# One pipeline over both directions of a selective scan layer

## The chip, the cores and the metric

The kernel runs on 1 core of one Trainium2 chip. It is one program that holds eight layers of a small network one behind the other. The metric is the device time of one execution in microseconds, the median over several runs. The core has five engines with a queue of instructions each: PE (TensorE, matmuls), DVE (VectorE), ACT (ScalarE), POOL (GpSimd) and SP (SyncE), which here only issues DMAs. They are tied together by semaphores.

## The reference, cut to what matters

The layer concerned is a bidirectional Mamba block. x is 8 sequences of 512 times 256 (D_INNER is 512, the state has 16 values). Each direction computes:

```
xi, z = split(x @ in_w.T)
u = silu(causal_conv(xi) + conv_b)
dt, Bm, Cm = split(u @ xproj_w.T)
delta = softplus(dt @ dt_w.T + dt_b);  A = -exp(Alog)
h[t] = exp(delta*A) * h[t-1] + delta*Bm*u        (the selective scan)
y[t] = sum_n h[t]*Cm + u*Dp
out = (y * silu(z)) @ out_w.T + x
```

The backward direction does the same with weights of its own on the sequence turned round in time, and its output is turned back. Both outputs, side by side, are multiplied by proj_w, and proj_b is added. As this is a sum over the two halves of proj_w, the forward half can be kept in DRAM and the backward half added to it.

## The kernel before, in words

`mamba_layer` (L1946) calls `mamba_direction` (L1390) twice, first with the forward weights (tiles named fw_...), then with the backward ones (bw_...). Each call allocates its tiles and semaphores, runs one block in which all five engines have their own instruction streams, and ends with SP clearing all of the call's semaphores (L67 to L72). No engine gets into the next block before the last one has left this one.

Within a call the work is 8 rows (one sequence each) of 32 steps. The 512 inner channels are 4 chunks of 128 partitions; a step s works on chunk s // 8 and two of the 16 state values. Per step:

- ACT makes dA = exp(delta*A) (`decay`, L1674), two steps ahead; PE spreads B over the partitions into PSUM (`spread_b`, L1517), one step ahead; DVE multiplies it by du (`drive`, L1884, the instruction of L1889) and scans (`scan`, L1892, the instruction of L1897) into G.
- SP has loaded the C values of the step (L1489, 512 KB, a ring of 4; a load waits until POOL has finished the step four back); POOL multiplies G by them (L1828); PE adds up over the state in PSUM (`add_up`, L1525), two steps behind, beginning each chunk with the skip matrix, the identity times Dp.

A row also has a head and a tail. The **head** prepares a row: normalise (ACT, L1657), turn it (PE, L187) and copy it to xT (L1688), input projection (`inner`, L1540), taps and convolution (ACT L1697, POOL L1782), silu, xproj (L1560), dt (L1569), the softplus in pieces (ACT; DVE L1853; POOL `log1p` L1803; DVE L1857 for delta), du (POOL L1809) and the gate z (`gate`, L1549, silu L1738). The **tail** finishes it: y times the gate (DVE L1864), output matrix (`project_out`, L1579), plus x (L1871), projection (`project`, L1594), then bias or the forward half (L1879 and L1882), and a DMA to DRAM (`store`, L1502). In the backward call `fetch` (L1498) first brings the forward half.

Heads and tails are spread over the steps by tables written by hand (PE_AT, ACT_AT, DVE_AT, POOL_AT, L1408 to L1412). In row b every engine runs, between the steps' own instructions, the head of row b + 1 and the tail of row b - 1:

```
for s in range(STEPS):
    ...
    if not last: head(b + 1, 1 - p, s)
    if not first: tail(b - 1, s, last)
```

So only the head of a direction's row 0 (L1639 to L1644 on PE) and the tail of its row 7 (L1648 to L1651) run by themselves. The rows come unrolled from `rows_in_order` (L2375): row 0 has no tail slot, row 7 no head slot.

Weights are loaded by SP at the call's start (L1468 to L1477): six DMAs counted by `loaded`, four or five by `late_loaded`. PE waits for `loaded` ahead of its first `inner` and for `late_loaded` ahead of its first xproj; ACT, POOL and DVE wait for `loaded` too. ACT then makes A = -exp(Alog) (L1669, L1670) and POOL the four skip matrices (L1841).

## Time and profile before

| | us |
|---|---|
| median of 3 runs (6499.0 to 6505.93) | 6502.66 |
| the profiled execution, its device time | 6506.52 |
| its span in the trace | 6504.7 |
| PE busy (mean granted clock 0.834 of full) | 4417.0 |
| DVE busy | 4622.2 |
| ACT busy | 2879.1 |
| POOL busy | 2882.5 |

The busy times are sums over all eight layers. The layer here lies between 1906 and 4058 us of the span. Times in the trace are microseconds from the span's start; PEclk is the granted TensorE clock as a share of 2.4 GHz. In brackets behind an instruction stands how long its engine was idle before it and what ended that.

### The profile page before, as it was taken

What the parts mean: (1) busy time and instruction counts of PE and PEld (TensorE: products, weight loads), DVE (VectorE), ACT (ScalarE), POOL (GpSimd) and SP (SyncE); (2) the same over time, 40 slices, a digit from 0 to 9 for tenths busy, and PEclk for the clock granted to TensorE, in tenths of its full rate; (3) what the DMA queues carried; (4) which work ended last, traced back from release to release, by engine and by line L of the source; (5) the groups of instructions that cost most, each with busy time, mean ns of one, the idle gap of its engine ahead of it and who ended that gap; (6) DMA issues with size and microseconds to landing.
All of it is one profiled execution on the core that took longest, in us unless ns stands there. A gap on an engine that the chain in (4) does not pass through costs nothing. (4 is left out here: it accounts for less than half of the span.)

```text
span 6504.7 us, 68293 instructions
## 1 busy us (share of the span) xinstructions
PE 4417.0 (68%) x19724; PEld 2308.9 (35%) x19724; DVE 4622.2 (71%) x10426; ACT 2879.1 (44%) x5655; POOL 2882.5 (44%) x2088
## 2 busy tenths in 40 slices
PE   4300000898847988886888986399388887488884
PEld 2200000555523333332333332266143433244443
DVE  6699998554167999994999998522666765655556
ACT  3222221113426666654666663244144443177780
POOL 0289897002337878875888875111311110000000
PEclk7655555998868999998999999599688888699996
DMA  0200000002523444442444443323322220244430
GB/s 31 78 0 0 1 0 15 0 0 58 157 83 117 139 146 140 139 146 78 143 144 148 146 146 133 103 74 91 93 70 68 84 62 17 39 72 66 71 50 33
DMA packets 288203, 517.41 MB, mean 80 GB/s; under 512 B 36815, under 2 KB 197262, under 8 KB 287598
## 3 DMA queue, kind: packets, MB, share of 16 engines
q1 hardware_dynamic: 262510, 467.06, 24.5%
q0 software_dynamic: 12288, 33.57, 1.6%
q10 hardware_dynamic: 13056, 12.59, 0.6%
q8 instruction: 163, 2.67, 0.2%
q14 instruction: 186, 1.52, 0.1%
HBM read 428.82 MB, written 84.28 MB: 79 GB/s over the span
## 5 line engine op out<-in xcount | busy, mean ns | idle before, releaser
L1828 POOL TENSOR_TENSOR fw_G<-fw_G,fw_Cs 128x1024 f32<-128x1024 f32 x256 | 611.4, 2392 | 194.1 <-DVE fw_G L1897 192.7
L1828 POOL TENSOR_TENSOR bw_G<-bw_G,bw_Cs 128x1024 f32<-128x1024 f32 x256 | 611.2, 2391 | 194.2 <-DVE bw_G L1897 192.8
L1897 DVE TENSOR_TENSOR_SCAN bw_G<-bw_dA,bw_B 128x1024 f32<-128x1024 f32 x256 | 584.8, 2284 | 32.6 <-ACT bw_dA L1680 6.6
L1897 DVE TENSOR_TENSOR_SCAN fw_G<-fw_dA,fw_B 128x1024 f32<-128x1024 f32 x256 | 584.8, 2284 | 31.6 <-ACT fw_dA L1680 6.1
L1532 PE MATMUL bw_py<-bw_G,ident 128*128 128x512 f32 x1024 | 492.4, 604 | 6.7 <-POOL bw_G L1828 5.5
L1532 PE MATMUL fw_py<-fw_G,ident 128*128 128x512 f32 x1024 | 492.3, 604 | 6.1 <-POOL fw_G L1828 4.8
L3237 DVE CUSTOM_DVE_ANT_0 causal_prob<-causal_far,causal_pscore 128x384 f32<-128x384 f32 (+3 forms) x512 | 243.5, 486 | 283.5 <-PE causal_pscore L3000 281.6
L480 PE MATMUL scan_pk<-ident,qkv 64*128 64x64 f32 x384 | 51.9, 317 | 543.0 <-ACT scan_kqv L508 510.0
L525 ACT ACTIVATE scan_seen<-scan_states 128x1024 f32<-128x1024 f32 x128 | 131.1, 1024 | 617.5 <-DVE scan_states L637 470.7
L1680 ACT ACTIVATE bw_dA<-bw_delta,bw_A 128x511 f32<-128x511 f32 x512 | 334.9, 717 | 154.5 <-DVE bw_G L1897 154.0
L1680 ACT ACTIVATE fw_dA<-fw_delta,fw_A 128x511 f32<-128x511 f32 x512 | 334.9, 717 | 153.5 <-DVE fw_G L1897 152.9
L2762 ACT ACTIVATE lsh_prob<-lsh_pscore,lsh_top 128x512 f32<-128x512 f32 x256 | 175.9, 687 | 457.9 <-DVE lsh_top L2841 457.1
L3137 ACT ACTIVATE causal_prob<-causal_prob,causal_top 128x384 f32<-128x384 f32 (+3 forms) x512 | 286.6, 560 | 165.0 <-DVE causal_top L3237 162.4
L2840 DVE TENSOR_REDUCE lsh_top<-lsh_pscore 128x1 f32<-128x512 f32 x256 | 176.2, 688 | 245.1 <-PE lsh_pscore L2682 244.5
L580 POOL TENSOR_TENSOR tmp<-scan_seen,scan_kqv 128x1024 f32<-128x1024 f32 x128 | 300.7, 2349 | 48.8 <-ACT scan_seen L525 42.4
L584 POOL TENSOR_TENSOR tmp<-tmp 128x512 f32<-128x512 f32 (+2 forms) x384 | 304.1, 792 | 30.1
L2576 POOL TENSOR_TENSOR lsh_tied<-lsh_same,lsh_later 128x512 bf16<-128x512 bf16 x64 | 79.0, 1234 | 527.7 <-DVE lsh_same L2826 527.1
L1889 DVE TENSOR_TENSOR fw_B<-fw_B,fw_du 128x1024 f32<-128x1024 f32 x256 | 309.0, 1207 | 4.0 <-PE fw_B L1522 2.6
L1889 DVE TENSOR_TENSOR bw_B<-bw_B,bw_du 128x1024 f32<-128x1024 f32 x256 | 309.0, 1207 | 2.4 <-POOL bw_du L1809 1.4
L3007 PE MATMUL causal_pturn<-ident,causal_prob 128*128 128x128 f32 x1280 | 238.6, 286 | 59.6 <-ACT causal_probT L3145 54.9
L1532 PEld LDWEIGHTS bw_py<-bw_G,ident 128*128 128x128 f32 x1024 | 195.3, 193 | 188.7 <-issue 141.6
L1532 PEld LDWEIGHTS fw_py<-fw_G,ident 128*128 128x128 f32 x1024 | 195.3, 192 | 187.6 <-issue 141.4
(527 smaller groups left out, 11256.0 us busy)
## 6 DMA issues: line engine op xcount, KB each, us to landing
fw_Cs<-c_rows SPq DMA_DIRECT2D x256, 512.0 KB, 3.6
bw_Cs<-c_rows SPq DMA_DIRECT2D x256, 512.0 KB, 3.6
lsh_stack<-lsh_query_parts SPq DMA_DIRECT2D x256, 128.0 KB, 3.0
causal_stack<-qk_parts SPq DMA_DIRECT2D x256, 128.0 KB, 7.0
lsh_others<-lsh_angles SPq DMA_DIRECT2D x64, 256.0 KB, 4.0
sorted_x<-scan_blank SPq DMA_DIRECT2D x2, 6144.0 KB, 28.8
moe_xs<-sorted_x SPq DMA_DIRECT2D x48, 256.0 KB, 3.3
moe_sorted_y<-moe_ys ACTq DMA_DIRECT2D x48, 256.0 KB, 3.7
```

The costliest lines, as they stand in the source:

```text
L580: chain.link(pool.tensor_tensor(times_q[:, :, :, :], seen[:, n % 2 * G:(n % 2 + 1) * G, :, :], kqv[:, h % 2, tokens, 1, :].unsqueeze(2).br ...
L584: chain.link(pool.tensor_tensor(times_q[:, :, :, 0:width], times_q[:, :, :, 0:width], times_q[:, :, :, width:2 * width], ALU.add))
L1532: done = pe.matmul(py[:, c % 2, :], core.ident[:, :], G[:, s % REUSE, i, :], start=False, stop=q == NQ - 1 and i == Q - 1)
L1680: done = act.activation(dA[:, s % RING, i, 1:], delta[:, p, c, 1:], ACT.Exp, scale=A[:, c, Q * q + i:Q * q + i + 1])
L1828: pool.tensor_tensor(G[:, s % REUSE, :, :], G[:, s % REUSE, :, :], Cs[:, s % RING, :, :], ALU.mult).then_inc(hc_ready, 1)
L1889: dve.tensor_tensor(B[:, s % 2, :, :], B[:, s % 2, :, :], du[:, p, c, :].unsqueeze(1).broadcast_to([P, Q, SEQ]), ALU.mult).then_inc(g_read ...
L1897: dve.tensor_tensor_scan(flat(G[:, s % REUSE, :, :]), flat(dA[:, s % RING, :, :]), flat(B[:, s % 2, :, :]), 0.0, ALU.mult, ALU.add).then_i ...
L2762: act.activation(prob[:, n % 4, :], pscore[:, n % 2, :], ACT.Exp, bias=top[:, n % 4, 1:2], scale=SCALE, accum_out=total[:, p, i, h:h + 1]) ...
L2840: chain.link(dve.reduce_max(top[:, n % 4, 0:1], pscore[:, n % 2, :], AX.X))
L3007: last = pe.transpose(pturn[:, n % 2, j, :], prob[:, n % 4, j * P:(j + 1) * P], core.ident[:, :])
L3137: act.activation(part, part, ACT.Exp, bias=top[:, n % 4:n % 4 + 1], scale=-1.0, accum_out=total[:, 0, i, h:h + 1]).then_inc(s.exp_ready, 1)
L3237: dve.tensor_tensor_reduce(out=prob[:, n % 4, 0:width], in0=far[:, h, SEQ - width:], in1=pscore[:, n % 2, 0:width], scale=1.0, scalar=LARG ...
```

## The change

`mamba_direction` becomes `both_scans`, called once with both weight sets. One block runs 16 rows (`PASSES`); row b belongs to direction `side(b)` = b // 8, takes sequence b % 8, and is turned in time if it is of the second direction. Rows 0 and 15 are the first and the last; all others have a head and a tail slot. Small weights (A, cw, vec, xproj_w, proj, skip) get a slot for each direction; the second direction's are loaded by SP after row 0's C loads. POOL makes the second skip matrices and ACT the second A at the end of row 2. The input projection in_w, dt_w and the output matrix out_w have one slot: SP reloads in_w and dt_w after the last C load of row 6, once z_ready and dt_ready say that row 7's head has read them, and out_w at step 20 of row 8, once row 7's tail has. At the start in_w and dt_w are loaded first, and PE waits for them alone (`in_loaded`) ahead of `inner`.

```diff
-def mamba_direction(core, name, flipped, c_dram, part_dram, w, proj_dram, bias_dram=None):
-    adds = bias_dram is None
+def both_scans(core, c_dram, part_dram, sides, proj_drams, bias_dram):
...
+    DIRS = len(sides)
+    PASSES = DIRS * BATCH
...
-        in_w, xproj_w, dt_w = sb("in_w", [P, KC, 2 * CI * P]), sb("xproj_w", [P, CI, XD]), sb("dt_w", [R, CI * P])
-        out_w, proj = sb("out_w", [P, CI, DIM]), sb("proj", [P, KC, DIM])
+        in_w, xproj_w, dt_w = sb("in_w", [P, KC, 2 * CI * P]), sb("xproj_w", [P, DIRS, CI, XD]), sb("dt_w", [R, CI * P])
+        out_w, proj = sb("out_w", [P, CI, DIM]), sb("proj", [P, DIRS, KC, DIM])
...
-        LOADS, LATE_LOADS = 16 * 6, 16 * (4 if adds else 5)
-
-        def time(ap):
-
-            return ap[:, ::-1] if flipped else ap
+        LOADS, LATE_LOADS, IN_LOADS = 16 * 5, 16 * 2, 16 * 2
+        AT_OTHER = 2
+
+        def side(b):
+
+            return b // BATCH
+
+        def time(b, ap):
+
+            return ap[:, ::-1] if side(b) else ap
+
+        def passes_in_order(row):
+
+            for b in range(PASSES):
+                row(b, b % 2, first=b == 0, last=b == PASSES - 1, more=b < PASSES - 2)
...
+            def load_weights(d):
+                w = sides[d]
+                for dst, src in ((A, w["Alog"]), (cw, w["conv_w"])):
+                    sp.dma_start(dst[:, d, :, :], src.rearrange("(k p) n -> p k n", p=P)).then_inc(loaded[d], 16)
+                with nc.allow_non_contiguous_dma(reason="short vectors"):
+                    for i, n in enumerate(("conv_b", "dt_b", "Dp")):
+                        sp.dma_start(vec[:, d, i, :], w[n].rearrange("(k p) -> p k", p=P)).then_inc(loaded[d], 16)
+                for dst, src in ((xproj_w, w["xproj_w"]), (proj, proj_drams[d])):
+                    sp.dma_start(dst[:, d, :, :], src.rearrange("(k p) n -> p k n", p=P)).then_inc(late_loaded[d], 16)
+
+            def load_in(d):
+                wait_from(sp, z_ready, CI * BATCH * d)
+                sp.dma_start(in_w[:, :, :], sides[d]["in_w"].rearrange("(k p) n -> p k n", p=P)).then_inc(in_loaded, 16)
+                wait_from(sp, dt_ready, CI * BATCH * d)
+                sp.dma_start(dt_w[:, :], sides[d]["dt_w"]).then_inc(in_loaded, 16)
+
+            def load_out(d):
+                wait_from(sp, out_ready, KC * BATCH * d)
+                sp.dma_start(out_w[:, :, :], sides[d]["out_w"].rearrange("(k p) n -> p k n", p=P)).then_inc(out_loaded, 16)
+
+            load_in(0)
+            load_weights(0)
+            load_out(0)
+            sp.dma_start(bias[:, :], row_of(bias_dram).broadcast_to([P, DIM])).then_inc(bias_loaded, 16)
...
-                    if s == 18 and b + 1 < BATCH:
+                    if s == 18 and b + 1 < PASSES:
                         store_c(b + 1)
-                    if s == 6 and adds and b > 0:
+                    if s == 6 and b > BATCH:
                         fetch(b - 1)
                     if s == 26 and b > 0:
                         store(b - 1)
+                    if s == STEPS - 1 and b == BATCH - 2:
+                        load_in(1)
+                    if s == 20 and b == BATCH:
+                        load_out(1)
...
-            for b in range(BATCH):
+            for b in range(PASSES):
                 row(b)
+                if b == 0:
+                    load_weights(1)
...
             def inner(b, p, c):
+                if b % BATCH == 0 and c == 0:
+                    pe.wait_ge(in_loaded, IN_LOADS * (side(b) + 1))
...
             def xproj(b, p, half):
+                if b % BATCH == 0 and half == 0:
+                    pe.wait_ge(late_loaded[side(b)], LATE_LOADS)
...
                 if at == 0:
+                    pe.wait_ge(out_loaded, 16 * (side(b) + 1))
                     pe.wait_ge(y_ready, CI * (b + 1))
...
-                if s == PE_AT["xi"][0]:
-                    pe.wait_ge(loaded, LOADS)
-                if s == PE_AT["xd"][0]:
-                    pe.wait_ge(late_loaded, LATE_LOADS)
                 head(0, 0, s)
-            pe.wait_ge(consts, 3 + CI)
+            pe.wait_ge(consts, 3)
...
+            def negative_exp(d):
+                act.wait_ge(loaded[d], LOADS)
+                chain.link(act.activation(A[:, d, :, :], A[:, d, :, :], ACT.Exp))
+                chain.link(act.activation(A[:, d, :, :], A[:, d, :, :], ACT.Copy, scale=-1.0))
+
+            negative_exp(0)
...
+                if b == AT_OTHER:
+                    negative_exp(1)
                 chain.restart()
...
+                if b == AT_OTHER:
+                    spread_skip(1)
...
-                    if not adds:
+                    if side(b) == 0:
...
                     else:
-                        dve.wait_ge(fetched, 16 * b + 16)
+                        dve.wait_ge(fetched, 16 * (b - BATCH + 1))
...
-    mamba_direction(core, "fw", False, c_rows[0], part, fw, proj_w[0:DIM, :], proj_b)
-    mamba_direction(core, "bw", True, c_rows[1], part, bw, proj_w[DIM:2 * DIM, :])
+    both_scans(core, c_rows, part, (fw, bw), (proj_w[0:DIM, :], proj_w[DIM:2 * DIM, :]), proj_b)
```

## Rows read from the trace of the kernel before

**Rows 1.** Page, costliest groups: group xcount | busy, mean ns | idle before, releaser

```profile
L1897 DVE TENSOR_TENSOR_SCAN bw_G<-bw_dA,bw_B 128x1024 f32<-128x1024 f32 x256 | 584.8, 2284 | 32.6 <-ACT bw_dA L1680 6.6
```

**Rows 2.** Windows of the layer: length; busy of PE, PEld, DVE, ACT, POOL; PEclk; DMA

```profile
1984.40:2109.20 124.80, 100.89 (x242) 40.02 (x243) 118.25 (x69) 82.46 (x115) 97.61 (x50) 0.93 0.38 130
2109.20:2846.20 737.00, 656.14 (x1729) 282.16 (x1728) 716.13 (x445) 478.50 (x663) 608.15 (x307) 0.98 0.41 142
2109.20:2231.20 122.00, 109.20 (x289) 46.95 (x288) 118.81 (x74) 80.06 (x112) 102.00 (x52) 0.99 0.41 143
2231.20:2355.50 124.30, 110.18 (x289) 47.51 (x288) 120.47 (x74) 80.04 (x112) 99.95 (x52) 0.97 0.40 140
2846.20:2961.40 115.20, 86.48 (x230) 35.71 (x229) 112.03 (x71) 39.52 (x61) 75.51 (x33) 1.00 0.40 137
2961.40:2979.40 18.00, 13.80 (x39) 6.72 (x37) 3.49 (x6) 0.00 (x0) 2.34 (x1) 1.00 0.00 1
2979.40:2985.40 6.00, 0.00 (x0) 0.00 (x0) 0.00 (x0) 0.00 (x0) 0.00 (x0) 0.65 0.22 89
2985.40:3058.60 73.20, 38.88 (x68) 15.63 (x68) 5.84 (x4) 41.36 (x53) 34.95 (x27) 0.69 0.20 59
3058.60:3181.80 123.20, 99.33 (x242) 39.32 (x243) 118.44 (x69) 82.39 (x115) 97.49 (x50) 0.94 0.38 132
3181.80:3919.20 737.40, 656.02 (x1729) 281.97 (x1728) 716.36 (x445) 478.57 (x664) 608.11 (x307) 0.98 0.43 146
3919.20:4034.40 115.20, 86.47 (x230) 35.72 (x229) 112.02 (x71) 39.49 (x61) 75.49 (x33) 1.00 0.42 142
```

**Rows 3.** Waits of DVE, 1985 to 4034: total us, times, longest

```profile
DVE fw_G L1897 <- ACT fw_dA L1680: 6.1, 3, 5.1
...
DVE fw_B L1889 <- PE fw_B L1522: 2.6, 5, 1.7
```

**Rows 4.** Timeline of DVE: last forward scan, first backward one: start, us

```profile
2959.15 2.29 DVE L1897 TENSOR_TENSOR_SCAN fw_G<-fw_dA,fw_B 128x1024 f32<-128x1024 f32 x1
...
3047.53 2.29 DVE L1857 SCALAR_TENSOR_TENSOR bw_delta<-bw_du,bw_delta 128x2048 f32<-128x2048 f32 x1 [6.62 <-POOL bw_delta L1803]
...
3058.58 2.29 DVE L1897 TENSOR_TENSOR_SCAN bw_G<-bw_dA,bw_B 128x1024 f32<-128x1024 f32 x1 [6.14 <-ACT bw_dA L1680]
```

**Rows 5.** Timeline at the block boundary

```profile
2979.14 0.32 SPq L1504 DMA_DIRECT2D part<-tmp  x1
2985.41 0.11 POOL L1832 MEMSET bw_dA<- 128x8 f32 x1 [21.56 <-POOLq L68]
```

**Rows 6.** DMA issues of the backward start: count, KB, median us to landing

```profile
bw_in_w<-in_bw_in_w SPq DMA_DIRECT2D x1, 1024.0 KB, 5.2
...
bw_xproj_w<-in_bw_xproj_w SPq DMA_DIRECT2D x1, 224.0 KB, 4.5
```

**Rows 7.** Timeline of SP's queue in the forward start

```profile
1909.62 3.04 SPq L1474 DMA_DIRECT2D fw_xproj_w<-in_fw_xproj_w  x1
```

**Rows 8.** Timelines around the beginnings of rows 1 and 7

```profile
2113.73 1.89 PE L1546 MATMUL fw_pw<-fw_xT,fw_in_w 128*128 128x512 f32 x4
...
2828.28 1.88 PE L1557 MATMUL fw_pw<-fw_xT,fw_in_w 128*128 128x512 f32 x4
...
2836.80 0.32 SPq L1489 DMA_DIRECT2D fw_Cs<-c_rows  x1
...
2848.55 2.37 POOL L1828 TENSOR_TENSOR fw_G<-fw_G,fw_Cs 128x1024 f32<-128x1024 f32 x1
```

**Rows 9.** L1857's instructions: duration ns min/median/max, first and last start

```profile
L1857 DVE SCALAR_TENSOR_TENSOR bw_delta<-bw_du,bw_delta x8: 2293/2903/4497, 3047.5 to 3897.0; 128x2048 f32<-128x2048 f32 x8
```

**Rows 10.** Timelines: A and skip at the backward start, POOL in row 1

```profile
2992.19 0.26 ACT L1669 ACTIVATE bw_A<-bw_alog 128x64 f32<-128x64 f32 x1 [4.62 <-DMA bw_vec<-in_bw_Dp]
...
2993.61 1.48 POOL L1841 TENSOR_TENSOR bw_skip<-ident,bw_vec 128x128 f32<-128x128 f32 x4
...
2115.14 2.36 POOL L1828 TENSOR_TENSOR fw_G<-fw_G,fw_Cs 128x1024 f32<-128x1024 f32 x1 [1.17 <-DVE fw_G L1897]
```

More of the change, by code:

```diff
@@ L1387, in row_stats @@
     dve.sem_inc(ready, 1)
-def mamba_direction(core, name, flipped, c_dram, part_dram, w, proj_dram, bias_dram=None):
-    adds = bias_dram is None
+def both_scans(core, c_dram, part_dram, sides, proj_drams, bias_dram):
     nc = core.nc
+    name = "scans"
+    w = sides[0]
+    DIRS = len(sides)
+    PASSES = DIRS * BATCH
     CI = w["Alog"].shape[0] // P
@@ L1440, in mamba_direction @@
         pw = ps("pw", [P, 2, SEQ])
-        loaded, late_loaded, consts = sem("loaded"), sem("late_loaded"), sem("consts")
+        consts = sem("consts")
+        loaded, late_loaded = [sem(f"loaded{d}") for d in range(DIRS)], [sem(f"late_loaded{d}") for d in range(DIRS)]
         names = ("pick_half conv_part xn_ready turned xT_ready x_ready xi_ready tap_ready conv_ready u_ready z_ready z_read sz_ready xd_ready xd_copied xd_read "
@@ L1529, in add_up @@
                     wait_from(pe, y_ready, CI * b + c - 1)
-                    pe.matmul(py[:, c % 2, :], skip[:, c, :], u[:, b % 2, c, :], start=True, stop=False)
+                    if b % BATCH == 0 and c == 0:
+                        pe.wait_ge(consts, 3 + CI * (side(b) + 1))
+                    pe.matmul(py[:, c % 2, :], skip[:, side(b), c, :], u[:, b % 2, c, :], start=True, stop=False)
                 for i in range(Q):
@@ L1564, in xproj @@
                 for c in range(CI // 2 * half, CI // 2 * (half + 1)):
-                    last = pe.matmul(pw[0:XD, 0, :], xproj_w[:, c, :], u[:, p, c, :], start=c == 0, stop=c == CI - 1)
+                    last = pe.matmul(pw[0:XD, 0, :], xproj_w[:, side(b), c, :], u[:, p, c, :], start=c == 0, stop=c == CI - 1)
                 if half == 1:
@@ L1600, in project @@
                     for k in range(KC):
-                        done = pe.matmul(pw[:, bank, j % 2 * DIM:(j % 2 + 1) * DIM], cat[:, k, j * P:(j + 1) * P], proj[:, k, :],
+                        done = pe.matmul(pw[:, bank, j % 2 * DIM:(j % 2 + 1) * DIM], cat[:, k, j * P:(j + 1) * P], proj[:, side(b), k, :],
                                          start=k == 0, stop=k == KC - 1)
@@ L1679, in decay @@
                 for i in range(Q):
-                    done = act.activation(dA[:, s % RING, i, 1:], delta[:, p, c, 1:], ACT.Exp, scale=A[:, c, Q * q + i:Q * q + i + 1])
+                    done = act.activation(dA[:, s % RING, i, 1:], delta[:, p, c, 1:], ACT.Exp, scale=A[:, side(b), c, Q * q + i:Q * q + i + 1])
                 done.then_inc(dA_ready, 1)
@@ L1687, in head @@
                     for k in range(KC):
-                        last = act.activation(time(xT[:, p, k, :]), pw[:, k, :], ACT.Copy)
+                        last = act.activation(time(b, xT[:, p, k, :]), pw[:, k, :], ACT.Copy)
                     last.then_inc(xT_ready, 1)
@@ L1745, in tail @@
                 for k in range(KC):
-                    last = act.activation(cat[:, k, :], time(xT[:, p, k, :]), ACT.Copy)
+                    last = act.activation(cat[:, k, :], time(b, xT[:, p, k, :]), ACT.Copy)
                 last.then_inc(x_ready, 1)
@@ L1768, in _ @@
                 decay(0, 0, s)
-            rows_in_order(row)
-            tail(BATCH - 1, (BATCH - 1) % 2, True)
+            passes_in_order(row)
+            tail(PASSES - 1, (PASSES - 1) % 2, True)
         @block.gpsimd
@@ L1876, in tail @@
                     own = y[:, 2 * half:2 * half + 2, :]
-                    if not adds:
+                    if side(b) == 0:
+                        if b == 0 and half == 0:
+                            dve.wait_ge(bias_loaded, 16)
                         wait_from(dve, stored, 16 * b)
```

90 lines of the change are left out of this document (38 added, 52 removed).

## The prediction, made before the changed kernel ran

> **What bounds the kernel now.** I read the page first. Over the whole span no engine is full, so its averages decide nothing here. Among the costliest groups stands the scan on the vector engine (L1897, 2284 ns) [rows 1], once per step, 32 steps to a row and 8 rows to a direction.
>
> Then I cut the layer into windows at the first scan of chosen rows [rows 2]. A middle row takes 122.0 us, or 124.3 us in some cases, and DVE is busy 118.8 to 120.5 us of it: the vector engine sets the pace. The list of its waits [rows 3] confirms it. In the forward direction's eight rows together it waited 2.6 us for PE's B and 6.1 us for ACT's dA, and 5.1 us of the latter in one wait, at the start. PE has 109 us of work in such a row, POOL 102, ACT 80.
>
> Between the directions the picture turns over. The last forward scan starts at 2959.15 and takes 2.29 us; the first backward scan starts at 3058.58 [rows 4]. For 97.1 us there is no scan. This is one critical path in three pieces: the last row's tail (18.0 us, DVE busy 3.5), store, semaphore clearing and the block boundary (6.0 us, nothing busy), and the backward direction's first head (73.2 us, DVE busy 5.8) [rows 2]. The head is a sequence over ACT, PE and POOL, which DVE's timeline shows as waits of 6.6 and 6.1 us [rows 4]. The boundary shows in the timeline [rows 5]: the part store is issued at 2979.14, and the next block's first memset comes at 2985.41.
>
> **What the change removes.** With 16 rows in one pipeline, row 7 is followed by row 8 at the ordinary distance. The scan of row 8's step 0 comes one step after the scan of row 7's step 31. So the gap of 3058.58 - 2961.44 = 97.1 us goes whole. The tail of row 7 is done inside row 8, and the head of row 8 inside row 7; both exist as code slots that every middle row already runs. The layer's own start and end stay: they are the forward head and the backward tail, with the same instructions.
>
> **What it adds to row 7.** That row now carries a head. Without one it took 115.2 us (the window from 2846.2) [rows 2]. With head and tail, twelve middle rows took 737.0 + 737.4 = 1474.4 us [rows 2], a mean of 122.9. The price is 122.9 - 115.2 = 7.7 us, between 6.8 (a short row) and 9.1 (a long one). **Row 8** had a head and no tail, and a slow start: 123.2 us. As a middle row it takes 122.9, so -0.3, between -1.2 and +1.1. The tail adds DVE work there, but the start of a direction, where the first scans wait for dA and PE runs at the lower clock (PEclk 0.94), is gone.
>
> The sum: -97.1 + 7.7 - 0.3 = -89.7 us.
>
> **The moved and added loads.** *Input projection and dt matrix.* They are issued behind row 6's last C load. Gates of row 7's head are their last readers: the L1557 matmuls at 2828.28 last 1.88 us, so the wait on z_ready is over by 2830.2. The last C load of the row goes out at about 2833.2 (a load is released when POOL finishes the step four back, 3.5 us apart; the next is at 2836.80 [rows 8]). In_w then goes out near 2833.6 and lands 5.2 us later [rows 6], at about 2839. The first reader is inner of row 8, in step 1 of row 7. In row 1, the first such matmul starts at 2113.73, which is 4.5 us after the row's beginning at 2109.2 [rows 2, 8]; in row 7 that would be 2850.7. Slack: 11 us. Behind these on SP's queue stands the C load of row 7's step 0. It is issued at 2836.80 now and POOL uses it at 2848.55 [rows 8]: even 5.2 us later on the wire it is in time. Cost 0, upper bound the whole landing, 5.2 us, if PE had to wait. *Output matrix*: issued at step 20 of row 8, needed by row 8's tail in row 9, more than half a row later; 0. *Seven small and middle loads after row 0.* On SP they take 0.5 us each, but xproj_w's issue held the queue for 3.04 us in the forward start [rows 7]: about 6 us by the upper bound. The C load behind them is due 3.5 us after the one in front, so it leaves 2.5 us late; its cover is the same 11 us of lead. Should that cover be gone, POOL stands for up to 3 us once. xproj_w lands in 4.5 us [rows 6]; its reader is eight rows away. *POOL's skip matrices and ACT's A* move from the head to the end of row 2: 1.48 us and 2 x 0.26 us [rows 10]. POOL has 1.17 us idle in one early step of each row [rows 10] and more in the next, so the lateness is worked off within two steps; ACT has 40 us idle in a row. Cost 0, at most 1.5 us. *Part rows*: row 7's store now leaves at step 26 of row 8 and the next row's fetch at step 6 of row 9, twelve steps behind it; DVE needs that fetch at step 22, so it costs 0 too. The extra waits on PE (in_loaded, out_loaded, late_loaded, consts) stand in front of the head's or tail's first matmul, with the B spread of the next step queued behind them and DVE waiting for that. They are all satisfied by then. Against that, some weight waits of PE, DVE and ACT in the forward start are gone; they were over before ACT needed them, so 0. I take 0 for all of this and keep +5 for the range.
>
> **Long and short rows.** The two values 122.0 and 124.3 are worth understanding, because the merged pipeline draws them afresh. L1857 (delta) takes 2.29 us at the pipeline's start, where POOL is idle, 2.9 us in the median and up to 4.5 us [rows 9]. The row differs by the phase at which it meets POOL, and the long row, from 2231.2, has the lower PEclk (0.97 against 0.99 in the row before it) [rows 2]: a short fall of the clock makes PE late and shifts the meeting. 1474.4 us is 12 x 122.0 plus 4.5 times 2.3, so about a third of the rows are long. Over 14 middle rows I expect some five; two or eight are possible, which is -7 or +7 us.
>
> The Trainium skill has a rule for that meeting (SBUF - State Buffer, "Two separate sides"): VectorE and GpSimd share one port pair as an exclusive lock, and a vector instruction with two SBUF inputs waits until a running GpSimd instruction has ended. The trace agrees: 4.5 - 2.3 = 2.2 us extra is just below one L1828 (2.37 us) [rows 8]. Were every merged row caught by the lock, it would be the second rival below.
>
> **Number and reference.** The sum is made against the profiled execution: 6506.52 us (span 6504.7), which is 3.9 us above the median of 6502.66. 6506.5 - 89.7 = 6416.8; on the median, 6413.
>
> **Rivals.**
>
> 1. *Seam stalls* (chance 0.07). In_w would be late for inner of row 8, and the C loads would starve behind the weight bursts. For it: PE executes in order, and DVE takes B from it 3.5 us later at the most. Against: 11 us of slack. Priced at one exposed in_w landing, 5.2, plus one exposed xproj-like block of 6 us: 6413 + 11 = 6424.
>
> 2. *Every row long* (0.04). All 14 middle rows at 124.3 instead of 122.9: +19.6, so 6433. Against it: the rows of both directions vary in the same way, and the seam is only one place.
>
> 3. *The head doesn't overlap* (0.02). If something in row 7 held up the head of row 8, such as SP's wait in front of in_w, only tail and boundary would be saved: 18.0 + 6.0, about 6480. Against it: the wait is satisfied 3 us before SP comes to it.
>
> 4. *Slower than before* (0.02): the TensorE clock. The gap is the one long stretch in which PE rests (PEclk 0.65 and 0.69). If without it the clock fell to its lower level, 1.2 GHz, for whole rows, PE's 109 us of work would become up to 218 and PE would be the bound: about +95 us a row. From one such row on the gain is gone; two give 6413 + 190 = 6603. Against it: six rows in succession keep 0.98 [rows 2], and nothing there falls with time.
>
> **How the numbers follow.** The forecast has 0.82; 0.03 is for what I haven't seen, mostly other layers or the layer's start moving by some us. The range is 6403 to 6428: below, seven us fewer through short rows and three of run spread (6499.0 to 6505.93); above, seven for long rows, five for exposed loads and three of spread; it takes in the first rival. A measurement can tell some 0.2% (13 us) from no change. All cases but the fourth and a share of the unseen lie far beyond that on the fast side: faster 0.97, same 0.01, slower 0.02.
>
> **What would show it.** In the changed profile: one name for the scans; the first scan of row 8 follows the last of row 7 by 3.5 us; row 7 takes 122 to 124 us; in_w's second load lands before PE's first inner of row 8; DVE's largest wait in the layer after its start is under 2 us; from the first scan's start to the last one's end it takes 4034.4 - 1984.4 - 90 = 1960 us [rows 2]. It would be wrong if DVE shows a wait near the seam, if POOL waits for a C load behind the weights, if PEclk in the second half is under 0.97, or if layers outside have changed length.

## The result, and the profile after

The changed kernel takes **6416.39 us** in the median of 4 runs (6411.47 to 6422.96), beside 6501.26 (6499.0 to 6505.93, 4 runs) for the kernel before: 84.9 us less, a ratio of 0.987 (0.9854 to 0.9885). The forecast was 6413 in a range of 6403 to 6428. The profiled execution took 6411.47 us, its span is 6409.7.

Windows of the changed kernel, cut as in [rows 2]: length; busy time and count of PE, PEld, DVE, ACT and POOL; PEclk; DMA share; GB/s. They are the first head, row 0, rows 1 to 6, row 7, row 8, rows 9 to 14, row 15, and the last tail.

```profile
1902.60:1982.30 79.70, 38.07 (x67) 15.74 (x68) 36.19 (x95) 42.56 (x54) 35.15 (x27) 0.65 0.19 56
1982.30:2106.50 124.20, 100.37 (x238) 39.90 (x243) 118.17 (x70) 82.52 (x116) 97.59 (x50) 0.93 0.40 135
2106.50:2843.30 736.80, 652.97 (x1697) 282.11 (x1728) 716.22 (x445) 480.87 (x669) 609.13 (x311) 0.98 0.43 143
2843.30:2965.60 122.30, 107.17 (x283) 46.04 (x288) 118.78 (x75) 80.17 (x112) 101.97 (x52) 1.00 0.42 142
2965.60:3089.90 124.30, 109.86 (x284) 47.48 (x288) 120.39 (x75) 80.04 (x112) 99.94 (x52) 0.97 0.44 144
3089.90:3826.60 736.70, 654.06 (x1697) 282.80 (x1728) 716.14 (x444) 478.21 (x663) 607.57 (x307) 0.98 0.44 146
3826.60:3942.20 115.60, 86.17 (x227) 35.84 (x229) 112.04 (x71) 39.59 (x61) 75.47 (x33) 1.00 0.44 142
3942.20:3966.20 24.00, 13.39 (x38) 6.59 (x36) 3.48 (x6) 0.00 (x0) 2.34 (x1) 0.90 0.13 44
```

The three windows of [rows 2] between the last forward row and the first backward one are gone. In their place row 7 (from 2843.3) and row 8 (from 2965.6) are two middle rows like any other, with DVE busy 118.8 and 120.4 us. Row 7 was 115.2 us long and is 122.3; row 8 was 123.2 and is 124.3.

DVE's timeline at the seam: start, duration, instruction. The first scan of row 8 is the one at 2965.57.

```profile
2962.03 2.29 DVE L1947 TENSOR_TENSOR_SCAN scans_G<-scans_dA,scans_B 128x1024 f32<-128x1024 f32 x1
2964.23 1.21 DVE L1939 TENSOR_TENSOR scans_B<-scans_B,scans_du 128x1024 f32<-128x1024 f32 x1
2965.57 2.29 DVE L1947 TENSOR_TENSOR_SCAN scans_G<-scans_dA,scans_B 128x1024 f32<-128x1024 f32 x1
```

In [rows 4] 99.43 us lay between the starts of these two scans; now it is 3.54, one ordinary step. Between the end of one and the start of the other lay 97.1 us; now it is 1.25 us, in which DVE makes the product with B (L1939), as in every step. That 1.25 us is part of row 7's new length.

DVE's waits in the changed kernel, 1985 to 3945 (behind the first scan, which waited 4.6 us for ACT's dA): what it waited for, us in total, times, longest.

```profile
DVE scans_sz L1912 <- PE scans_py L1569: 2.9, 6, 0.5
DVE scans_B L1939 <- PE scans_B L1557: 2.6, 6, 1.4
DVE scans_G L1947 <- DVE scans_B L1939: 1.9, 4, 0.5
```

Over sixteen rows the longest wait is 1.4 us, and it lies in row 0. Around the seam, from 2840 to 2980, DVE waited 0.5 us in all. Where did the time come from? The layer, from its first DMA to the next layer's first, took 2152.3 us (1906.28 to 4058.60) and takes 2063.6 (1902.58 to 3966.21): 88.7 less. What lies outside the layer, whose code is the same, makes the rest of the 95.0 us between the two profiled spans: 4352.4 us before, 4346.1 after.

SP's queue at the seam and then behind row 0 (an excerpt; the other loads of that burst are left out), in the changed kernel:

```profile
2830.30 0.32 SPq L1516 DMA_DIRECT2D scans_Cs<-c_rows  x1
2830.66 0.43 SPq L1493 DMA_DIRECT2D scans_in_w<-in_bw_in_w  x1
2831.14 0.46 SPq L1495 DMA_DIRECT2D scans_dt_w<-in_bw_dt_w  x1
...
2093.51 0.32 SPq L1516 DMA_DIRECT2D scans_Cs<-c_rows  x1
2095.99 1.37 SPq L1487 DMA_DIRECT2D scans_vec<-in_bw_Dp  x1
2098.59 0.39 SPq L1516 DMA_DIRECT2D scans_Cs<-c_rows  x1
```

in_w was issued straight behind row 6's last C load, at 2830.66, and needed 6.2 us to land; dt_w, which PE waits for together with it, went out at 2831.14 and landed 7.5 us later, so both were there by 2838.6. The first reader on PE:

```profile
2847.76 1.96 PE L1585 MATMUL scans_pw<-scans_xT,scans_in_w 128*128 128x512 f32 x4
```

That leaves 10.9 us for in_w, and 9.1 us for the pair on which PE waits. Behind row 0 the burst of seven loads kept SP for 4.7 us (2093.83 to 2098.59), and its C load went out 5.1 us after the one in front instead of 3.5. POOL did not notice: in the layer it waited for no DMA, only for DVE's scans and for itself.

### The profile page after: what moved, and what is told of

The parts are those of the page before. It is cut to its first block and busy times, and to the rows that moved or that the text cites. A ratio compares the mean times of both kernels' runs of the same rounds, so it can differ in the third digit from the quotient of the medians.

```text
span 6409.7 us, 68065 instructions
## 1 busy us (share of the span) xinstructions
PE 4367.8 (68%) x19525; PEld 2304.8 (36%) x19724; DVE 4620.8 (72%) x10426; ACT 2876.4 (45%) x5656; POOL 2872.1 (45%) x2084
## 3 DMA queue, kind: packets, MB, share of 16 engines
q8 instruction: 163, 2.67, 0.2%
## 5 line engine op out<-in xcount | busy, mean ns | idle before, releaser
L1871 POOL TENSOR_TENSOR scans_G<-scans_G,scans_Cs 128x1024 f32<-128x1024 f32 x512 | 1223.5, 2394 | 361.1 <-DVE scans_G L1947 358.0
L1947 DVE TENSOR_TENSOR_SCAN scans_G<-scans_dA,scans_B 128x1024 f32<-128x1024 f32 x512 | 1169.0, 2283 | 56.9 <-ACT scans_dA L1721 4.6
L1569 PE MATMUL scans_py<-scans_G,ident 128*128 128x512 f32 x2048 | 985.6, 604 | 8.1 <-POOL scans_G L1871 5.4
L1721 ACT ACTIVATE scans_dA<-scans_delta,scans_A 128x511 f32<-128x511 f32 x1024 | 669.5, 717 | 255.1 <-DVE scans_G L1947 253.7
L1939 DVE TENSOR_TENSOR scans_B<-scans_B,scans_du 128x1024 f32<-128x1024 f32 x512 | 617.5, 1206 | 4.2 <-PE scans_B L1557 2.6
L1569 PEld LDWEIGHTS scans_py<-scans_G,ident 128*128 128x128 f32 x2048 | 390.8, 192 | 369.7 <-issue 283.2
L1557 PE MATMUL scans_B<-scans_parts,scans_pick 128*128 128x512 bf16 x940 | 292.2, 386 | 229.1 <-DVE scans_G L1947 223.2
L1557 PEld LDWEIGHTS scans_B<-scans_parts,scans_pick 128*128 128x128 bf16 x1024 | 80.3, 98 | 552.0 <-DVE scans_G L1947 398.7
L626 DVE TENSOR_TENSOR scan_prod<-scan_states,scan_kqv 128x256 f32<-128x256 f32 x512 | 190.0, 411 | 57.3 <-ACT scan_prod L519 57.0
L3189 ACT ACTIVATE causal_probT<-causal_pturn 128x384 f32<-128x384 f32 (+3 forms) x512 | 215.7, 422 | 0.7 <-PE causal_pturn L3051 0.7
```

The source lines that it names most:

```text
L1557: last = pe.matmul(B[:, s % 2, i, :], pick[:, Q * (s % NQ) + i, :], parts[:, p, :], start=True, stop=True)
L1569: done = pe.matmul(py[:, c % 2, :], core.ident[:, :], G[:, s % REUSE, i, :], start=False, stop=q == NQ - 1 and i == Q - 1)
L1721: done = act.activation(dA[:, s % RING, i, 1:], delta[:, p, c, 1:], ACT.Exp, scale=A[:, side(b), c, Q * q + i:Q * q + i + 1])
L1871: pool.tensor_tensor(G[:, s % REUSE, :, :], G[:, s % REUSE, :, :], Cs[:, s % RING, :, :], ALU.mult).then_inc(hc_ready, 1)
L1939: dve.tensor_tensor(B[:, s % 2, :, :], B[:, s % 2, :, :], du[:, p, c, :].unsqueeze(1).broadcast_to([P, Q, SEQ]), ALU.mult).then_inc(g_read ...
L1947: dve.tensor_tensor_scan(flat(G[:, s % REUSE, :, :]), flat(dA[:, s % RING, :, :]), flat(B[:, s % 2, :, :]), 0.0, ALU.mult, ALU.add).then_i ...
```

## Why five rows are longer

Of the 14 middle rows nine take 121.9 to 122.4 us and five 124.3 to 124.6, row 8 among them. The prediction had seen the two kinds and expected about five. What makes them is visible in row 8. PE's timeline of the changed kernel, steps 23 to 25 (what it waited for in brackets; L1569 adds up y, L1596 is the gate, L1557 spreads B):

```profile
3051.14 1.03 PE L1557 MATMUL scans_B<-scans_parts,scans_pick 128*128 128x512 bf16 x2 [3.81 <-DVE scans_G L1947]
3051.97 3.62 PE L1569 MATMUL scans_py<-scans_G,ident 128*128 128x512 f32 x4
3055.39 2.73 PE L1596 MATMUL scans_pw<-scans_xT,scans_in_w 128*128 128x512 f32 x4
3058.38 1.88 PE L1569 MATMUL scans_py<-scans_G,ident 128*128 128x512 f32 x4
3060.10 1.88 PE L1596 MATMUL scans_pw<-scans_xT,scans_in_w 128*128 128x512 f32 x4
```

and DVE's in the same stretch:

```profile
3059.95 2.29 DVE L1947 TENSOR_TENSOR_SCAN scans_G<-scans_dA,scans_B 128x1024 f32<-128x1024 f32 x1
3062.45 1.23 DVE L1939 TENSOR_TENSOR scans_B<-scans_B,scans_du 128x1024 f32<-128x1024 f32 x1 [0.21 <-PE scans_B L1557]
3064.77 2.28 DVE L1947 TENSOR_TENSOR_SCAN scans_G<-scans_dA,scans_B 128x1024 f32<-128x1024 f32 x1
3068.08 4.16 DVE L1905 SCALAR_TENSOR_TENSOR scans_delta<-scans_du,scans_delta 128x2048 f32<-128x2048 f32 x1
3072.16 2.27 DVE L1947 TENSOR_TENSOR_SCAN scans_G<-scans_dA,scans_B 128x1024 f32<-128x1024 f32 x1
```

PE had rested for 3.81 us, waiting for a scan. The granted clock is down behind that (0.69 from 3048 to 3054, 0.62 from 3054 to 3058; the lower of the two levels is 1.2 GHz). The four add-up matmuls of one step take 3.62 us and those of the next 1.88; the gate takes 2.73 and then 1.88. The second gate block follows in the very next step, so PE has no slack in which to catch up, and B comes late. The intervals of three steps show the price. Scan to scan they are 3.70, 4.82 and 7.39 us here, where a short row has 3.54, 3.92 and 6.13: 0.16 + 0.90 + 1.26 = 2.3 us, the whole difference between the kinds. The last term, the largest, is no wait of DVE: delta (L1905) started later and took 4.16 us instead of 2.9.

PE rests for 3.8 us (4.2 in row 12) at this place in all 14 middle rows. What sets the long rows apart is what the clock does then. Read in windows of 2 us, it is at its lower level for 6.8 us in each of the five long rows, for 3.4 us in seven of the short ones, and in the two others, rows 1 and 7, it doesn't fall at all. The same split, without exception, stands in the profile of the kernel before and in that of e0. Why the same rest is followed by one or the other is open.

Why delta takes longer is seen beside POOL's products. First row 8, then row 7, a short one:

```profile
3065.43 4.66 POOL L1871 TENSOR_TENSOR scans_G<-scans_G,scans_Cs 128x1024 f32<-128x1024 f32 x2
...
2945.05 2.90 DVE L1905 SCALAR_TENSOR_TENSOR scans_delta<-scans_du,scans_delta 128x2048 f32<-128x2048 f32 x1
...
2943.45 9.13 POOL L1871 TENSOR_TENSOR scans_G<-scans_G,scans_Cs 128x1024 f32<-128x1024 f32 x3
```

In row 7 delta starts 1.6 us into the first of these products and meets only its rear. In row 8 it starts 2.65 us behind the first one's start, so it has missed that one and is 0.3 us into the second, which ends at 3070.09; delta ends 2.15 us behind that.

## The experiments

The kernel before took 6505.12 us (6494.23 to 6517.23, 9 runs) beside the first four, 6507.60 (6494.77 to 6512.48, 9) beside the next four and 6491.06 (6478.62 to 6501.15, 15) beside the last two. Edits are of the changed kernel if nothing else is said.

**The changed kernel once more (e0_again)**, with no edit.

> The changed kernel once more, unedited, for a tighter time. Theory: inside the layer the change is worth 88.7 us (2152.3 to 2063.6 us from the layer's first instruction to the next layer's first DMA); what the two profiled executions differ by beyond that, 3.6 us ahead of the layer and 2.6 us behind it, is variation of layers that the change doesn't touch. Then the medians differ by 83 to 92 us, and a second profile has the layer at 2062 to 2066 us. Rival: the merged pipeline also changes what follows; then the part behind the layer is again 2 to 3 us shorter than in the kernel before.

6422.81 us (6403.52 to 6430.33), ratio 0.9875 (0.9856 to 0.9893): 82.3 us less than before, within the first result's interval. That is just under the 83 to 92 us expected. Four of its 14 middle rows were long. Its layer took 2064.9 us, inside the 2062 to 2066 expected, and outside the layer 4336.8 us, 9.3 less than in the first profile. The outside of the layer varies far more than the layer does: behind it lie 2431.1 us here, 2443.5 in the first profile and 2446.1 in the kernel before, so that part differs by 12 us between two profiles of one kernel, and the rival's 2 to 3 us can't be told from that. This run is called the control below.

**The second direction's head by itself (e1_head_alone).** Merged block, reloaded weights and merged tail stay. Only the head of row 8 no longer runs in row 7's steps but behind them.

```diff
-                    if not last:
+                    if not last and b != BATCH - 1:
                         head(b + 1, 1 - p, s)
...
+                if b == BATCH - 1:
+                    for s in range(STEPS):
+                        head(b + 1, 1 - p, s)
```

(the same on PE, ACT, POOL and DVE, with row 8's first B and dA behind it; normalise and the store of row 8's C values move with it).

> One part undone: the second direction's first head (row 8) is run by itself behind row 7's last step, on all engines; tails still overlap and there is still one block. Theory (three pieces in series): the exposed head comes back, 73.2 us less the 7.7 us that row 7 gets shorter by, plus about 4 us as row 7's last product no longer overlaps: 65 to 72 us above the changed kernel, so about 6484. Rival 1 (the gain is the block boundary and the two layers' start): it would stay within 20 us of the changed kernel. Rival 2 (the pause gives PE its clock back): the rows after the pause would be quicker than those of the changed kernel; theory has them at 122.0 and 124.3 us, as there.

6469.42 us (6457.4 to 6476.14), ratio 0.9946 (0.9927 to 0.9965): 46.6 us slower than the control beside it. Windows of this kernel: row 7, the pause, row 8.

```profile
2845.50:2961.10 115.60, 85.90 (x232) 36.39 (x235) 112.05 (x71) 41.52 (x65) 75.40 (x33) 1.00 0.40 137
2961.10:3023.00 61.90, 36.01 (x63) 13.68 (x62) 5.83 (x4) 37.65 (x45) 27.69 (x20) 0.73 0.10 35
3023.00:3146.10 123.10, 108.85 (x273) 47.01 (x279) 118.92 (x74) 83.53 (x117) 99.61 (x50) 0.95 0.42 141
```

Row 7 is back at 115.6 us and a pause of 61.9 us with 5.8 us of DVE work is back too, so the overlap of the head is what most of the gain is. The size was a miss: I expected the layer to be 65 to 72 us longer, and it is 54.5 longer than in the first profile (2118.1). ACT's normalise and PE's turn needed nothing of row 7 and began beside its last steps, and no weights had to be awaited (before, ACT waited 4.62 us for the last small load [rows 10], ahead of xT). PE's first input projection starts 0.5 us ahead of the pause (2960.60), where it started 8.8 us into the block before (2994.16 behind 2985.4), and its first eight matmuls take 3.67 us instead of 5.69. So the pause is 61.9 us and not 73.2, and 61.9 less the 6.7 that row 7 gets back is 55.2.

The run also tests the rival about the clock. If PE's rest between the directions was worth something to the rows behind, they would be quicker here. Behind the pause they take 123.15, 121.98, 121.98, 124.3, 122.33, 121.98, 124.3 and 115.6 us, no quicker than without it.

**The input projection later (e2_late_in, e4_late_in3).** The load is issued behind row 7's seventh or fourth C load, instead of behind row 6's last.

```diff
-                    if s == STEPS - 1 and b == BATCH - 2:
+                    if s == 6 and b == BATCH - 1:
                         load_in(1)
```

(`s == 3` in e4.)

> The reload of the input projection and the dt matrix is moved from the end of row 6 to step 6 of row 7, the latest place that doesn't lock up. By the trace the load would be issued near 2855.8 and land 5 to 6 us later, at 2861 to 2862, where PE's first inner of row 8 was at 2847.8: PE waits 14 us. Theory: DVE has about 3 us of cover (B is spread one step ahead), so it stalls for 10 to 13 us once and the kernel is 10 to 13 us slower than the changed one; in the changed kernel the load is hidden with over 10 us to spare. Rival (the head's work has slack in its row and catches up): under 4 us slower.

> A smaller dose of e2_late_in: the same reload at step 3 of row 7, a place three steps earlier. In e2 PE waited 14.4 us for the load and row 7 took 138.3 instead of 122.3 us, 16.0 more. Theory (no cover at all, and PE comes back at half clock): the load is issued about 10 us earlier than in e2, PE waits some 4 us, and row 7 takes 4 to 7 us longer than 122.3. Rival (a few microseconds are covered by B being spread a step ahead): under 2 us longer.

e2 takes 6431.63 us (6428.54 to 6440.13), ratio 0.9883 (0.9865 to 0.9901); e4 6426.3 (6405.17 to 6432.78), ratio 0.9879 (0.9864 to 0.9894). In e2 the load leaves at 2858.29, and PE, with the next steps' spreads of B queued behind this block, stands:

```profile
2858.29 0.43 SPq L1493 DMA_DIRECT2D scans_in_w<-in_bw_in_w  x1
2864.80 3.78 PE L1585 MATMUL scans_pw<-scans_xT,scans_in_w 128*128 128x512 f32 x4 [14.38 <-DMA scans_dt_w<-in_bw_dt_w]
```

Row 7 as a window of e2:

```profile
2845.70:2984.00 138.30, 109.80 (x283) 47.26 (x288) 119.04 (x74) 80.30 (x112) 102.14 (x52) 0.94 0.38 134
```

Its DVE work is the same 119 us, the length 138.3 instead of 122.3. A wait of 14.4 us costs 16.0: nothing of it is hidden, and 1.6 come on top; PE wakes at the lower clock (3.78 us for four matmuls that took 1.96), which is about that much. In e4 the wait is 4.1 us and the row 128.2 us long, 5.9 more:

```profile
PE scans_pw L1585 <- DMA scans_dt_w<-in_bw_dt_w: 4.1, 1, 4.1
```

Counted from the row's start, the load leaves 14.2 us later in e4 and 25.2 us later in e2 than in the changed kernel. Less the waits, that puts the latest harmless place 10.1 and 10.8 us behind where the change put it, beside the 9.1 of its own trace, and past that every microsecond is paid, with interest. In the timed runs e2 is 8.8 us above the control of its batch, less than the 15.4 by which its profiled layer is longer. The control's runs alone spread by 27 us, so only the profile prices such a wait, and there only row 7: the whole layer of e4 takes 2065.6 us, 0.7 more than the control's, largely because its first head and its row 0, which the edit doesn't touch, were 4.3 us shorter.

**Delta at the start of DVE's step (e3_delta_first).** If the long rows come from delta meeting POOL's product, it should help to give it another place. The edit moves the head's other long instruction too, L1901 in step 22.

```diff
                 for s in range(STEPS):
+                    if not last:
+                        head(b + 1, 1 - p, s)
                     drive(b, p, s)
...
-                    if not last:
-                        head(b + 1, 1 - p, s)
                     scan(b, s)
```

> Only DVE's order within steps 22 and 27 is changed: the two instructions of the head with two SBUF inputs stand ahead of the product with B, so they start right at the scan's end, when POOL's product starts, and not in its middle. Theory (they wait for POOL's running instruction): both take 2.3 us every time (2.9 and up to 4.5 us for delta in the changed kernel), rows come out at 120.5 to 121.5 us and there are no long rows, 15 x 1 to 2 us = 15 to 35 us faster than the changed kernel; POOL's product then takes up to 2.3 us longer twice a row. Rival (long rows are due to the TensorE clock alone): delta stays at 2.9 and 4.3 us in turn, and the time within 5 us.

6457.85 us (6449.62 to 6459.43), ratio 0.992 (0.9904 to 0.9935): 35 us slower than the control, and 31.5 in the layer. The theory had the direction wrong. Rows 1 and 2 in one window of this kernel, 125.05 us each:

```profile
2107.10:2357.20 250.10, 218.72 (x566) 94.57 (x576) 243.27 (x149) 160.47 (x225) 203.87 (x103) 0.97 0.41 139
```

DVE is busy 121.6 us a row with the same instructions. Two of them have grown. One meeting in the timelines of DVE and POOL:

```profile
2185.91 4.47 DVE L1901 SCALAR_TENSOR_TENSOR scans_e<-scans_delta,scans_e 128x2048 f32<-128x2048 f32 x1
...
2185.88 2.35 POOL L1871 TENSOR_TENSOR scans_G<-scans_G,scans_Cs 128x1024 f32<-128x1024 f32 x1 [1.18 <-DVE scans_G L1947]
```

The scan's end releases POOL's product, and behind the scan DVE now issues L1901. The product starts 0.03 us earlier, and DVE's instruction takes 4.47 us where it takes 2.29 alone: 2185.88 + 2.35 + 2.29 = 2190.52, and it ends at 2190.38. It waited out the whole product. In one row of the 14, row 12, it went the other way round, and the row took 123.0 us instead of 125.1:

```profile
3562.57 2.27 DVE L1901 SCALAR_TENSOR_TENSOR scans_e<-scans_delta,scans_e 128x2048 f32<-128x2048 f32 x1
...
3562.73 4.32 POOL L1871 TENSOR_TENSOR scans_G<-scans_G,scans_Cs 128x1024 f32<-128x1024 f32 x1 [1.53 <-DVE scans_G L1947]
```

Here L1901 began 0.16 us ahead of the product, took 2.27 us, and it was the product that took 4.32 instead of 2.36.

This is the rule of the Trainium skill (SBUF — State Buffer, "SBUF: two separate sides") that the prediction weighed: of two instructions that want the shared port pair, the one that starts first holds it to its end. This trace agrees, in both directions. In the kernel as it was, the `drive` stands between scan and delta, and more than half of the product is over when delta starts.

**Delta one step later (e5_delta28).** `'delta': 28` instead of 27, away from the steps in which PE is late.

> DVE's delta instruction goes from step 27 to step 28, its place within the step unchanged. In e3, where it started at the scan's end, it took 3.7 us in the mean and every row 125 us; in the changed kernel it takes 2.9 us when it meets the rear part of POOL's product. Theory (it waits for whatever POOL instruction runs): POOL is still working off what the log instruction left, so it meets the product of step 27 early, takes 3.5 to 4.2 us, and middle rows take 123.0 to 124.5 us without two kinds. Rival (POOL has caught up and the meeting doesn't matter): 2.3 us, rows of 121.4 us.

6427.9 us (6414.19 to 6433.93), ratio 0.9873 (0.9857 to 0.9889). The two kinds of rows become one: 123.0 to 124.0 us, inside the 123.0 to 124.5 expected. L1905 in this kernel (min/median/max of its duration in ns):

```profile
L1905 DVE SCALAR_TENSOR_TENSOR scans_delta<-scans_du,scans_delta x16: 2293/3972/4000, 1974.1 to 3814.6; 128x2048 f32<-128x2048 f32 x16
```

Delta now meets the product badly in every row instead of in some; in the four rows in which PE is late it takes 3.54 us, in the others 3.97 to 4.00. The layer takes 2065.8 us, so nothing is won. Where delta meets POOL is set by the step, and by how late the row is.

**The gate spread over more steps (e6_z_spread).** If the second gate block right behind the first is what keeps PE from catching up, an idle step between them should end the long rows, with the clock as low as ever.

```diff
-    PE_AT = {..., 'z': (23, 24, 26, 27)}
+    PE_AT = {..., 'z': (23, 25, 27, 29)}
...
-              'z': (24, 25, 27, 28), 'silu_z': 29, 'xn': 22}
+              'z': (24, 26, 28, 30), 'silu_z': 31, 'xn': 22}
```

> The gate's matmuls go from steps 23, 24, 26, 27 to 23, 25, 27, 29 on PE (ACT's reads one step behind, its silu to step 31). In the changed kernel five of fourteen middle rows are long (124.3 us), and in each of them the granted clock is at its lower level for 6.8 us about step 24, just where two gate blocks of 1.9 us stand in neighbouring steps. Theory (PE falls behind there, B comes late, and delta then meets POOL badly): with a step between the blocks PE keeps up, no row is long, 5 x 2.3 = 12 us faster than the changed kernel. Rival (the clock alone decides): as many long rows as before, the same time within 4 us.

6406.23 us (6391.66 to 6412.94), ratio 0.9842 (0.9828 to 0.9856). Windows of this kernel: rows 1 and 2, row 7, row 8, rows 9 to 14.

```profile
2105.80:2349.80 244.00, 218.59 (x577) 93.94 (x576) 237.64 (x149) 160.03 (x224) 204.11 (x103) 0.99 0.41 143
2838.10:2960.50 122.40, 109.37 (x289) 46.79 (x288) 118.88 (x75) 80.14 (x112) 102.07 (x52) 0.99 0.42 145
2960.50:3082.40 121.90, 107.84 (x289) 46.21 (x288) 118.76 (x74) 80.08 (x112) 101.90 (x52) 1.00 0.44 146
3082.40:3814.80 732.40, 657.92 (x1729) 282.76 (x1728) 712.95 (x445) 478.57 (x663) 612.19 (x307) 0.98 0.43 147
```

Rows 9 to 14 take 732.4 us, 6 x 122.07, where the changed kernel took 736.7; no row of the 14 is over 122.4 us. No delta takes more than 2930 ns (4473 before the edit). The layer takes 2050.3 us, 13.3 less. PEclk over rows 9 to 14 is 0.98 in both, and the falls around step 24 are still there: 6.8 us at the lower level in four rows (4, 5, 9 and 13), 3.4 us in nine, none in one. In the changed kernel every row with the 6.8 us was long; these four take 122.0 to 122.4 us. So the low clock alone makes no long row; it does so with a gate block in the step behind it. In the layer this version is ahead of both the kernel before and the changed one. In the timed runs it is clearly ahead of the kernel before; against the changed kernel the intervals of the two ratios (0.9828 to 0.9856, 0.9854 to 0.9885) just touch.

**And PE's rest filled (e7_pe_fill).** As e6, and one projection block moves into the step in which PE had rested for 3.8 us.

```diff
-    PE_AT = {..., 'proj': (20, 21), 'z': (23, 25, 27, 29)}
+    PE_AT = {..., 'proj': (20, 22), 'z': (23, 25, 27, 29)}
```

(with it DVE 'end': (22, 24) and ACT 'xn': 25.)

> As e6, and the second half of the projection goes from step 21 to step 22 on PE, into the pause that DVE's first softplus instruction makes there (DVE's reading of it from 23 to 24, ACT's normalise from 22 to 25). Theory: the clock falls because PE rests in step 22, so with work there it falls less often or not at all, and rows are 122.0 us or less, 12 to 15 us faster than the changed kernel. Rival (the pause stays too long): the clock falls as in e6 and the time is that of e6.

6406.46 us (6404.3 to 6411.15), ratio 0.9847 (0.9833 to 0.986), a layer of 2048.7 us. PE's rest is 2.7 us now instead of 3.8. The clock is at its lower level for 3.4 us in nine of the 14 middle rows and doesn't fall in the five others; no row has the 6.8 us. So the theory was right about the clock, and it brings nothing that the timed runs can tell, as the rival had it: where DVE's work sets the pace, PE's clock matters only as far as it makes B late, and e6 had seen to that.

**The same edit in the kernel before (e8_before_z)**, to read the merge without long rows on either side. e6's gate slots, in the kernel before.

> The kernel before (two calls), with e6's gate slots in both directions and nothing else. Theory (long rows and the merge are independent): its six long rows of sixteen, 2.3 us each, go, 12 to 15 us faster than the kernel before, and the gap between its last forward and first backward scan stays at 97 us. The merge, read between this kernel and e6 with no long rows in either, is then worth 88 to 91 us in the layer. Rival (e6's gain needs the merged pipeline): no faster than the kernel before by more than 4 us.

6480.63 us (6472.31 to 6482.81, 11 runs), ratio 0.9981 (0.9972 to 0.999), 10.4 us less than before; in the layer it is 12.5 less. Expected were 12 to 15. No row of it is over 122.4 us. Its layer, then the gap between its directions:

```profile
1904.40:4044.30 2139.90, 1792.81 (x4608) 761.51 (x4608) 1932.46 (x1276) 1284.63 (x1779) 1648.74 (x833) 0.96 0.39 134
2954.20:3051.30 97.10, 52.37 (x107) 22.24 (x105) 9.30 (x9) 41.35 (x53) 37.25 (x28) 0.74 0.16 50
```

and e6's:

```profile
1904.10:3954.40 2050.30, 1771.47 (x4608) 756.04 (x4608) 1932.03 (x1276) 1284.33 (x1780) 1642.39 (x828) 0.97 0.41 140
```

The gap is 97.1 us again, and the merge alone is worth 2139.8 - 2050.3 = 89.5 us of the layer, with DVE busy 1932 us in both.

**Reading the sum a step later (e9_y_lag)**, on top of e6: `Y_LAG = LAG + 2` instead of `LAG + 1`, so that DVE takes y from PE later.

> e6 with the gate product (the reading of a finished chunk from PSUM) one step later, so that it stands ahead of delta in step 27 on DVE. In e6 delta takes 2.9 us, 0.6 of it a wait for POOL's product. Theory (it waits for the running POOL instruction to end): starting 0.3 to 0.7 us later it takes 2.3 us, the row stays or gets 0.3 us shorter, since the time only moves from waiting to the gate product: within 5 us of e6. Rival: ACT's first tap, which waits for the last chunk's gate product, now comes a step later and DVE waits for dA behind it: 1 to 3 us a row, 15 to 45 us slower than e6.

6405.69 us (6402.07 to 6407.23), ratio 0.987 (0.9855 to 0.9885) beside a kernel before at 6491.06. The layer takes 2061.1 us, 10.8 more than e6's. That fits neither side: the theory allowed 5, the rival wanted 15 to 45. Delta got shorter:

```profile
L1905 DVE SCALAR_TENSOR_TENSOR scans_delta<-scans_du,scans_delta x16: 2294/2670/2685, 1971.7 to 3805.1; 128x2048 f32<-128x2048 f32 x16
```

and every middle row is 0.9 us longer all the same (122.9). The loss sits in steps 9 to 12, whose intervals are 4.15, 3.91, 4.13 and 4.23 us against 4.51, 3.54, 3.54 and 3.91. Most of it is a wait for PE's B: over the layer DVE waited 11.5 us for it in 29 waits, in e6 0.6 us once.

```profile
DVE scans_B L1939 <- PE scans_B L1557: 11.5, 29, 1.7
```

For dA, the rival's wait, it was 1.5 us in all. Why PE is late there is open. Shortening one instruction by moving its neighbours is no gain while the neighbours meet something else.

## Why the prediction was right

**The gap, -97.1 us: right.** The two scans are one step apart, and e8 and e6, free of long rows, put the whole merge at 89.5 us of the layer, where the sum said 89.7.

**Row 7's head, +7.7, and row 8, -0.3: right as a mean, drawn otherwise.** Measured are 122.3 - 115.2 = +7.1 and 124.3 - 123.2 = +1.1, together +8.2 instead of +7.4. Row 8 happened to be a long one; in e6 it takes 121.9. It had been one in the kernel before too, where delta took 4.29 us in it. With the gate spread in both kernels row 8 takes 120.9 us without a tail (e8) and 122.0 with one (e6), so the tail costs 1.1 us; the slow start that the prediction set against it was mostly that long delta. e1 shows the other side: without its head row 7 is 115.6.

**Scan to scan: right.** From the first scan's start (1982.34) to the last one's end (3942.22) it takes 1959.9 us; 1960 was forecast. The layer as a whole gained 88.7 and not 90.1, as its first head took 79.8 us from the first DMA to the first scan and not 78.1. Over the twelve profiles that stretch is 77.6 to 80.9 us long, so this is spread, which I cannot explain further.

**Loads at the seam, 0: right, with the slack measured.** I had 11 us of slack for in_w, and the trace gives 10.9; but PE's wait is for dt_w too, which lands last, so the true slack is 9.1. The prediction had left that out. e2 and e4 show what the zero was worth: had the load been 14 or 4 us too late, 16.0 or 5.9 us would have been paid. The first rival had the mechanism right (PE in order, B queued behind the wait), but its condition did not occur, and its price was too low: it took one exposed landing at 5.2 us, where a wait of 4.1 already costs 5.9 and the two loads at the seam took 6.2 and 7.5 us to land. The third rival put the saving without the head's overlap at 24 us; e1, which does without it, keeps 34.2 us in the layer, as a head that runs alone inside one block takes 61.9 us and not 73.2.

**Seven loads behind row 0, skip matrices, A, part rows: 0, right.** The burst delayed a C load by 1.5 us (2.5 in the forecast), and POOL waited for none. POOL's skip matrices took 1.47 us at the end of row 2, and row 3 took 121.98.

**Long rows: number right, explanation half right.** About five of 14 were forecast, and five came; the control had four. "A short fall of the clock makes PE late and shifts the meeting" is the chain seen in row 8. But it lacked two conditions. Seven short rows have a fall of the clock too, half as long. And e6 keeps four of the long falls and loses the long rows. The two adjoining gate blocks are the part that could be changed, and 13 us lay there that the prediction did not see as something to be had. That every row might be long was refuted by nine short ones.

**The clock as the slower case: refuted.** PEclk is 0.98 over rows 9 to 14 and 1.00 in the last row. e1, with PE's rest between the directions back in place, gains nothing in the rows behind it.

**The number.** Between the medians lie 84.9 us, between the profiled executions 95.1, and the sum said 89.7; in the layer alone 88.7 were gained. What the medians lack is outside the layer or spread between runs: unedited code took 4337 to 4363 us in twelve profiles, and the runs of the control alone spread by 27 us. Where in the other layers this comes from stays open.

## What to carry to other kernels

Where two passes of the same pipeline follow each other, count the time from the last full-rate instruction of one to the first of the next, not only the boundary itself: here the boundary was 6 us and the drained and refilled pipeline 91. The price of the merge is the work that its rows then carry in addition (7 us for a head whose slots already existed), and a weight buffer can be reused without a second copy if the load leaves between its last reader and its next by more than its landing; issue the load late on purpose once to see where that edge lies. Where rows of equal work come in two lengths, look for what takes longer in the long ones, follow it back to the engine that was late, and give that engine an empty step behind its heavy one before you touch the instruction that shows the loss.

## What the runs showed of the hardware

- **A vector instruction pays for where it starts.** The same delta instruction on 128x2048 takes 2.29 us with POOL idle, and 2.67 (e9), 2.90 (changed kernel), 3.97 (e5) or up to 4.47 us as it starts later or earlier in POOL's 2.36 us product. In the five long rows of the changed kernel it starts 102.19 to 102.51 us into the row and takes 4.47 to 4.16 us, and it ends at 106.66 to 106.68 in all five. POOL pays as well: in the changed kernel three products of row 7 in a row, beginning at 2943.45, took 9.13 us instead of 7.1, while delta ran.
- **A start 0.03 us ahead decided it.** At the scan's end in step 21 of e3 POOL's product went first in 13 of 14 middle rows, and L1901 took 4.47 to 4.49 us; in the one row in which L1901 was ahead, by 0.16 us, it took 2.27. Over the layer the means of L1901 and L1905 were 4.33 and 3.72 us, where the changed kernel has 3.00 and 3.43. What decides which of the two is first is open.
- **PE at half clock after a rest, but not always.** After 14.4 us of waiting four matmuls took 3.78 us instead of 1.96. After 3.8 us of rest the adding up took 3.62 us in the long rows, 2.86 to 3.44 in seven others and 1.88, the full-clock time, in two. Whether it costs anything was decided by what stood in the next step.
